# Eight x buffers in the first FFN, later transposes, spread weight sums, later bias additions, and output weights cast in advance

### What is the reference?

```python
def ffn(x, weight):                       # weight 2048 x 2048
    alpha = max(mean(abs(weight)), 1e-8);  w_q = clip(round(weight / alpha), -1, 1)
    beta = max(max(abs(x), axis=-1) / 127, 1e-8);  x_q = clip(round(x / beta), -127, 127)
    return (x_q @ w_q.T) * alpha * beta

def rec(x):                               # D 2048, H 2560, conv of 4 taps, gated scan over time
    left = gelu(x @ Wl + bl)
    u = causal_depthwise_conv(x @ Wr + br, conv_w) + conv_b
    r, i = sigmoid(u @ Wa + ba), sigmoid(u @ Wi + bi)
    log_a = -8 * softplus(-lam) * r
    h[t] = exp(log_a)[t] * h[t-1] + sqrt(1 - exp(2 * log_a))[t] * i[t] * u[t]
    return (left * h) @ Wo + bo

x = x + 0.5 * ffn(layernorm(x), weight)   # x: 8 x 2048 x 2048, one batch element a core
x = x + rec(layernorm(x))
x = x + 0.5 * ffn(layernorm(x), weight)
```

### What does the change do?

- The first FFN has eight x buffers instead of five: three more lie where the raw FFN weights were, and are loaded once those are quantised. Later tiles reuse only the first five.
- The transposes of the normalised tiles are placed later in TensorE's program (`FLIPS`); ScalarE's order follows.
- The sums of the FFN weight are made at pairs 0 to 6 instead of two at each of the pairs 0 to 3, and the bias additions run at pairs 3 to 18 instead of 0 to 15.
- `WO` is cast to bf16 in memory during the gates, in 16 pieces, and the output projection loads from the cast copy; the second gather is issued in one part, after the last weight piece of the first column block.
- Waits at the start of the gates are moved to their first user, the first gate copy goes ahead of a square root, one multiplication of the last gate goes behind the seed addition, and the second gate weight load waits for the last u to come back.

```diff
-NX = (5, 7)
+NX = (8, 7)
+W_SUMS = [(0, 1)] + [(c,) for c in range(2, 8)] + [()] * 12
+FLIPS = {(3, 0, 15): 0, (4, 0, 15): 1, (5, 0, 10): 2, (6, 0, 8): 3, (6, 1, 15): 4, (14, 0, 15): 12,
+         (14, 1, 15): 13, (15, 1, 15): 14}
+FLIPS.update({(j, 1, 15): j - 2 for j in range(7, 14)})
-    x1 = [at("x%d" % i, D, F32, 132 + 8 * i) for i in range(5)]
+    x1 = [at("x%d" % i, D, F32, kb) for i, kb in enumerate((132, 140, 148, 156, 164, 96, 104, 112))]
...
+def x_slot(f, j):
+    return j % 7 if f else j if j < 8 else (j - 8) % 5
...
+    for j in (5, 6, 7):
+        po.wait_ge(S.wqd, 24 + j)
+        load_x(po, M, S, 0, j)
     for j in range(NTL):
         store_x(po, M, S, 0, j)
-        if j + NX[0] < NTL:
-            load_x(po, M, S, 0, j + NX[0])
+        if j < 5:
+            load_x(po, M, S, 0, j + 8)
+        elif 8 <= j < 11:
+            load_x(po, M, S, 0, j + 5)
...
-        if n < NTL:
-            add_bo(n)
-        if n < 4:
-            for c in (2 * n, 2 * n + 1):
-                store_sums(c)
-                if c + 2 < 8:
-                    load_w4(c + 2)
+        if n >= 3:
+            add_bo(n - 3)
+        for c in W_SUMS[n]:
+            store_sums(c)
+            if c + 2 < 8:
+                load_w4(c + 2)
...
     po.wait_ge(S.cv_done, KH)
+    po.wait_ge(S.u_in[2], 64)
     load_wy(1)
     load_wx(1)
     for b in range(2, KH):
         ...
         load_wx(b)
+        if b < 18:
+            k, o = (b - 2) // 4, (b - 2) % 4 * 2560
+            po.dma_start(out=M.s_wo[k][:, o:o + 2560], in_=M.WO[k][:, o:o + 2560]).then_inc(S.wo_cast, 16)
+    po.wait_ge(S.wo_cast, 256)
...
-    po.dma_start(out=M.wo0[1][:, 1280:5120], in_=M.WO[0][:, 6400:10240]).then_inc(S.wo0_ga_in[1], 16)
-    po.wait_ge(S.gt_mm, gate_done(19, P7))
-    for c in (12, 13, 14):
+    po.dma_start(out=M.wo0[1][:, 1280:5120], in_=M.s_wo[0][:, 6400:10240]).then_inc(S.wo0_ga_in[1], 16)
+    po.wait_ge(S.gt_mm, gate_done(19, P4))
+    po.dma_start(out=M.wo0[1][:, 0:1280], in_=M.s_wo[0][:, 5120:6400]).then_inc(S.wo0_ga_in[1], 16)
+    load_gat(1, 0, 12, S.gb_in)
+    for c in range(12, 17):
         load_gat_one(c)
-    po.wait_ge(S.gt_mm, gate_done(19, P3))
-    load_gat_one(15)
-    load_gat_one(16)
-    load_gat(1, 4, 12, S.gb_in)
-    po.wait_ge(S.gt_mm, gate_done(19, P4))
-    po.dma_start(out=M.wo0[1][:, 0:1280], in_=M.WO[0][:, 5120:6400]).then_inc(S.wo0_ga_in[1], 16)
-    load_gat(1, 0, 4, S.gb_in)
...
@@ tensor_program
-        ffn_half(j, 0)
-        if j == 3:
-            flip_zn(0)
-        if j == 4:
-            flip_zn(2)
-        ffn_half(j, 1)
-        flip_zn(1 if j == 3 else j - 1)
+        for h in range(2):
+            ffn_half(j, h)     # after chunk c: if (j, h, c) in FLIPS: flip_zn(FLIPS[j, h, c])
-    pe.wait_ge(S.gb_in, 144)
+    pe.wait_ge(S.gb_in, 128)
@@ scalar_program
+        if kh:
+            copy_p1(1)
         root(kh)
-    copy_p1(1)
@@ vector_program
     v.wait_ge(S.pr_mm, pair_done(NP - 1, P4))
-    v.wait_ge(S.lf2_st, 64)
-    v.wait_ge(S.pr_ev, evac_done(NP - 1, C21))
     v.wait_ge(S.u_in[0], 80)
-    v.wait_ge(S.u_in[1], 64)
     for c in range(6):
+        if c == 2:
+            v.wait_ge(S.u_in[1], 64)
         turned_u(M.tu1[c], M.u[c][:, lo], M.u[c][:, hi])
...
-        if n > 1:
+        if 1 < n < KH - 1:
             times_beta(n - 1, 1, k)
         v.wait_ge(S.gt_mm, gate_done(n, P6))
         v.wait_ge(S.g_p5, n)
         v.tensor_tensor(M.pq[wino_slot(n, P3)][:], M.pq[wino_slot(n, P6)][:], M.gr[0][:],
                         ALU.add).then_inc(S.g_seed, 1)
+        if n == KH - 1:
+            times_beta(n - 1, 1, k)
```

More of the change, by code:

```diff
@@ L247, in declare @@
     M.s_g = dt("s_g", [H, T], BF16, kind="ExternalOutput").ap()
+    M.s_wo = dt("s_wo", [4, 128, 10240], BF16, kind="ExternalOutput").ap()
     M.s_w8 = dt("s_w8", [8, 128, 8192], F8, kind="ExternalOutput").ap()
@@ L355, in allocate @@
     S.wq_st = sem("wq_st")
-    S.x_in = sems("x_in", NX[1])
-    S.x_st = sems("x_st", NX[1])
+    S.x_in = sems("x_in", NX[0])
+    S.x_st = sems("x_st", NX[0])
     S.last_st = sem("last_st")
@@ L419, in allocate @@
     S.wo_in = sems("wo_in", 3)
+    S.wo_cast = sem("wo_cast")
     S.xs_in = sems("xs_in", NXS)
@@ L480, in wf_half, with x_before @@
     return M.wf[c][:, half(h)]
+def x_slot(f, j):
+    return j % 7 if f else j if j < 8 else (j - 8) % 5
 def x_count(f, j):
-    s = j % NX[f]
-    earlier = len(range(s, NTL, NX[0])) if f == 1 and s < NX[0] else 0
-    return 16 * (j // NX[f] + 1 + earlier)
+    s = x_slot(f, j)
+    earlier = sum(x_slot(0, i) == s for i in range(NTL)) if f else 0
+    return 16 * (sum(x_slot(f, i) == s for i in range(j + 1)) + earlier)
+def x_before(f, j):
+    return j - NX[f] if f or j < 13 else j - 5
 def load_x(eng, M, S, f, j):
     src = M.xN if f == 0 else M.s_x2
-    s = j % NX[f]
+    s = x_slot(f, j)
     if j >= NX[f]:
-        eng.wait_ge(S.x_st[s], x_count(f, j - NX[f]))
+        eng.wait_ge(S.x_st[s], x_count(f, x_before(f, j)))
         if f == 0:
-            eng.wait_ge(S.zn_done, j - NX[f] + 1)
+            eng.wait_ge(S.zn_done, x_before(f, j) + 1)
     if f == 1:
@@ L628, in sync_program @@
         turn_xq(1, j)
-    s = 15 % NX[1]
+    s = x_slot(1, 15)
     for k, (a, b) in enumerate(((1024, 2048), (0, 512), (512, 1024))):
@@ L662, in add_bo @@
     def add_bo(j):
-        po.wait_ge(S.x_st[j % NX[0]], x_count(0, j))
+        po.wait_ge(S.x_st[x_slot(0, j)], x_count(0, j))
         po.dma_start(out=M.s_x1[rows(j), :], in_=M.vbo.to_broadcast([128, D]),
@@ L687, in load_w4 @@
             po.wait_ge(S.zn_done, NTL)
-            po.wait_ge(S.x_st[0], x_count(0, 15))
-            po.wait_ge(S.x_st[1], x_count(0, 11))
+            po.wait_ge(S.x_st[0], x_count(0, 13))
+            po.wait_ge(S.x_st[1], x_count(0, 14))
         if c >= 2:
@@ L756, in gpsimd_program @@
     po.wait_ge(S.g_sum, 4 * 18)
-    po.dma_start(out=M.wo0[0][:], in_=M.WO[0][:, 0:5120]).then_inc(S.wo0_ga_in[0], 16)
+    po.dma_start(out=M.wo0[0][:], in_=M.s_wo[0][:, 0:5120]).then_inc(S.wo0_ga_in[0], 16)
     for i in range(3):
@@ L797, in gpsimd_program @@
         po.dma_start(out=M.wo1[i // 2][:, o:o + 2560],
-                     in_=M.WO[1][:, i * 2560:(i + 1) * 2560]).then_inc(S.wo_in[0], 16)
+                     in_=M.s_wo[1][:, i * 2560:(i + 1) * 2560]).then_inc(S.wo_in[0], 16)
     for k, first, apart in ((2, 8, 3), (3, 20, 2)):
@@ L802, in gpsimd_program @@
             o = slice(i * 2560, (i + 1) * 2560)
-            po.dma_start(out=M.wo[k - 2][:, o], in_=M.WO[k][:, o]).then_inc(S.wo_in[k - 1], 16)
+            po.dma_start(out=M.wo[k - 2][:, o], in_=M.s_wo[k][:, o]).then_inc(S.wo_in[k - 1], 16)
     for g in (0, 1):
@@ L853, in ffn_half @@
             mm = ffn_mm(j, h, c, 1)
-        mm.then_inc(S.mm_pair, 1)
+            if c == KD - 1:
+                mm.then_inc(S.mm_pair, 1)
+            if (j, h, c) in FLIPS:
+                flip_zn(FLIPS[j, h, c])
     def wino_product(n, p):
@@ L1142, in center @@
             a.wait_ge(S.xq_done, g)
-        a.activation(out=M.y[f][:], in_=M.x[f][j % NX[f]][:], func=AF.Identity, scale=-1.0,
+        a.activation(out=M.y[f][:], in_=M.x[f][x_slot(f, j)][:], func=AF.Identity, scale=-1.0,
                      bias=mv(M, g, MEAN)).then_inc(S.y_done, 1)
@@ L1154, in spread @@
         a.wait_ge(S.tk_done, j // 4 + 1)
-        a.wait_ge(S.x_in[j % NX[1]], x_count(1, j))
+        a.wait_ge(S.x_in[x_slot(1, j)], x_count(1, j))
         if j:
             a.wait_ge(S.xq_done, 16 + j)
-        a.activation(out=M.y[1][:], in_=M.x[1][j % NX[1]][:], func=AF.Identity, scale=tok(M, NS2, j),
+        a.activation(out=M.y[1][:], in_=M.x[1][x_slot(1, j)][:], func=AF.Identity, scale=tok(M, NS2, j),
                      bias=tok(M, NB2, j)).then_inc(S.v_done, 1)
@@ L1177, in squares @@
             a.wait_ge(S.tz_pe, 2 * j)
-        then(a.activation(out=M.zsc[:], in_=M.x[0][j % NX[0]][:], func=AF.Square, bias=l2(j, NEGM),
+        then(a.activation(out=M.zsc[:], in_=M.x[0][x_slot(0, j)][:], func=AF.Square, bias=l2(j, NEGM),
                           accum_out=l2(j, SSQ)))
@@ L1184, in normalise @@
         then(a.activation(out=l2(j, NB), in_=l2(j, NEGM), func=AF.Identity, scale=l2(j, RS2)))
-        a.activation(out=M.zn[:], in_=M.x[0][j % NX[0]][:], func=AF.Identity, scale=l2(j, RS2),
+        a.activation(out=M.zn[:], in_=M.x[0][x_slot(0, j)][:], func=AF.Identity, scale=l2(j, RS2),
                      bias=l2(j, NB)).then_inc(S.zn_done, 1)
     def zn_out(j):
+        if j == 8:
+            for i in (5, 6, 7):
+                a.wait_ge(S.x_st[i], x_count(0, i))
         for q in range(2):
@@ L1239, in scalar_program @@
     zn_out(0)
[L1240 to L1257, removed]
+    for j in range(5, NTL):
+        rstd(j)
+        center(0, j)
+        squares(j - 4)
+        scale(0, j)
+        normalise(j - 4)
+        zn_out(j - 4)
+    for j in (12, 13, 14):
+        squares(j)
+        normalise(j)
+        zn_out(j)
     squares(15)
```

(18 more changed lines are left out.)

### What does the profiler show before the change?

The page is one execution under the profiler, slowest core; times in us unless marked ns, Lnnn a source line. Parts: engine busy times, 40 slices in busy tenths (PEclk is TensorE's granted clock), DMA queues, the critical chain, the costliest instruction groups (busy, mean ns, idle before and its releaser), DMA issues.

```text
span 1956.0 us, 23894 instructions; the slowest of 8 cores (1926.1 to 1956.0 us)
## 1 busy us (share of the span) xinstructions
PE 1824.8 (93%) x8582; PEld 830.8 (42%) x8582; DVE 1166.4 (60%) x1352; ACT 795.5 (41%) x734; POOL 178.1 (9%) x305
## 2 busy tenths in 40 slices
PE   0589999997999999989999999999995999999998
PEld 0234444443444444434444444444442444444443
DVE  6766662653227777756565665665654656675554
ACT  4678775221223333324656656566560000001110
POOL 2001101242111110000000000000010000000000
PEclk9999999998999999999999999999997999999999
DMA  9667545699876764454343443433378987658763
GB/s 301 211 167 206 171 140 141 117 182 175 138 131 115 133 131 86 127 125 89 80 107 69 93 82 72 91 71 75 77 174 211 220 190 225 192 143 253 225 186 119
DMA packets 144021, 285.58 MB, mean 146 GB/s; under 512 B 70176, under 2 KB 74400, under 8 KB 131616
## 3 DMA queue, kind: packets, MB, share of 16 engines
q0 software_dynamic: 37936, 183.00, 42.8%
q1 hardware_dynamic: 105968, 101.05, 17.9%
HBM read 240.49 MB, written 102.76 MB: 175 GB/s over the span
## 4 chain that ended last, share of the span: by engine, by line
PE 83%; DMA 8%; DVE 3%; ACT 2%; issue 2%; POOL 1%; another core or an unknown queue 0%; SPq 0%; DVEq 0%; ACTq 0%; POOLq 0%
PE pp L1073 28%; PE pp L995 20%; PE pp L1088 13%; PE pp L833 9%; PE pp L882 9%; DMA wf<-WfT 2%; DMA wo<-WO 2%; DMA w<-WP 2%; PE pp L947 1%; PE pp L1008 1%; DVE uacc L1721 1%; DMA u<-s_u 1%; PE pp L902 1%; DMA wr<-s_w 1%; DMA x<-xN 0%
## 5 line engine op out<-in xcount | busy, mean ns | idle before, releaser
L833 PE MATMUL pp<-wq,xqT 128*128 128x512 fp8e4 x1024 | 227.6, 384 | 3.6 <-ACT wq L1234 2.9
L995 PE MATMUL pp<-tz,ws 128*128 128x512 f16 x912 | 203.2, 379 | 2.7 <-DVE pp L1698 2.7
L1073 PE MATMUL pp<-u,wgt 128*128 128x512 bf16 x760 | 171.9, 382 | 3.1 <-ACT pp L1363 3.1
L1073 PE MATMUL pp<-u,gs 128*128 128x512 bf16 x760 | 171.8, 382 | 2.1 <-DVE pp L1865 2.1
L1073 PE MATMUL pp<-tu,gs 128*128 128x512 bf16 x760 | 170.2, 379 | 0.0
L1088 PE MATMUL pp<-wo,gatA 128*128 128x512 bf16 x640 | 141.5, 384 | 20.7 <-DMA wo<-WO 20.7
L833 PEld LDWEIGHTS pp<-wq,xqT 128*128 128x128 f16 x1024 | 100.2, 99 | 124.6 <-issue 9.9
L995 PE MATMUL pp<-z,wv 128*128 128x512 f16 x608 | 139.4, 383 | 12.9 <-DMA w<-WP 12.9
L1088 PE MATMUL pp<-wo,gatB 128*128 128x512 bf16 x640 | 138.6, 379 | 0.0
L995 PEld LDWEIGHTS pp<-tz,ws 128*128 128x128 bf16 x912 | 89.0, 98 | 110.7 <-issue 3.2
L1568 DVE SCALAR_TENSOR_TENSOR z<-pp,tok,z 128x1024 f32<-128x1024 f32 (+1 forms) x57 | 71.9, 1264 | 77.6 <-PE pp L882 77.6
(11 more groups left out here) (174 smaller groups left out, 2493.4 us busy)
## 6 DMA issues: line engine op xcount, KB each, us to landing
wgt<-WG POOLq DMA_DIRECT2D x20, 960.0 KB, 11.3
x<-xN POOLq DMA_DIRECT2D x16, 1024.0 KB, 7.2
wf<-WfT POOLq DMA_DIRECT2D x16, 1024.0 KB, 34.9
s_x<-x POOLq DMA_DIRECT2D x16, 1024.0 KB, 5.5
s_x<-vbo POOLq DMA_DIRECT2D x16, 1024.0 KB, 19.2
xs<-s_x SPq DMA_DIRECT2D x64, 256.0 KB, 6.0
s_x<-xs SPq DMA_DIRECT2D x64, 256.0 KB, 3.9
z<-s_x POOLq DMA_DIRECT2D x16, 1024.0 KB, 6.6
```

Source lines behind the costliest of these rows:

```text
L833: return pe.matmul(p[:, q * 512:(q + 1) * 512], M.xqT[0][j % len(M.xqT[0])][:, c * 128:(c + 1) * 128], M.wqh[h][c][:, q * 512:(q + 1) * 51 ...
L995: mm = pe.matmul(slot[:, q * 512:(q + 1) * 512], left[:, o + c * 128:o + (c + 1) * 128], right[:, m:m + 512], start=(fresh and c == 0), st ...
L1073: mm = pe.matmul(slot[:, k:k + 512], left[:, o + c * 128:o + (c + 1) * 128], right, start=(fresh and c == 0), stop=(c == 9), skip_group_ch ...
```

### How fast was the old version?

| what | before |
|---|---|
| median of 3 runs | 1952.29 us (1951.53 to 1954.57) |
| profiled execution | 1957.48 us, span 1956.0 us, slowest core 0 |
| spans of the eight cores | 1926.1 to 1956.0 us |
| TensorE (PE) matmul busy | 1824.8 us, 93% |
| VectorE, ScalarE, GpSimd busy | 1166.4, 795.5, 178.1 us |
| mean granted TensorE clock, core 0 | 0.984 |
| chain that ended last, by engine | PE 83%, DMA 8%, DVE 3%, ACT 2% |

### What was expected?

TensorE, busy for 93% of the span, was taken to set the end. Terms of 9 + 11 + 2 + 2 + 2 + 1 + 19 + 2 - 3 = 45 us took 1952 to 1907, further clock loss to 1905 us; range 1889 to 1924.

### Did it help?

Run time went up by 0.81%.

| | before | after |
|---|---|---|
| median of 10 runs | 1955.78 us | 1992.97 us (1968.86 to 2297.24) |
| ratio, runs with a lowered clock left out | | 1.0081, 95% interval 1.0055 to 1.0108 |
| profiled execution, core 0 | span 1956.0 us | span 1966.8 us |
| first matmul of the projections, core 0 | 321.8 us | 378.8 us |
| from there to the end, core 0 | 1634.2 us | 1588.0 us |

Slower by 0.8%, about 1972 us. All rows of after are of core 0, whose mean granted clock was 0.985 (0.984 before).

A forecast was written before the change was run, and what follows sets the result against it.

The forecast's parts named there:

- first term: First FFN: the 9.4 us wait for the normalised tile loses 9 us, as x tiles come earlier and transposes move later.
- The other terms: All gains forecast behind the first FFN, in us: 11 + 2 + 2 + 2 + 1 + 19 + 2 - 3.
- the 3 us given back: Output projection: second gather, issued last and wanted about 35 us later, is tight; 3 us taken off the gain.
- Output projection: Start of that stage: 20.7 us wait for the last weight piece nearly goes, 19 us, plus 2 us of clock.
- Projections: Weight tile wait of 12.9 us there loses 11 us, competing traffic being spread or later, plus about 2 us of clock.
- The wait for `u`: Start of the gates: 5.3 us for the stored u loses 2 us, as one weight load no longer competes.
- Gates: First gate copy, freed from a square root, gains 2 of 3.1 us; a multiplication moved at the last gates gains 1.
- The forecast of the other side: Cast reads delay gate weights in most first blocks; late gather and additions each add 20 us: about 1960 us; slower 0.03.

### Why was the prediction wrong?

The kernel was forecast at 1905 us, 50 us faster than before; it came out 0.8% slower, about 1972 us. The main cause is that ScalarE now scales a later tile before it normalises the one that TensorE needs next; of the 55 us that the changed first FFN loses, this order makes about 47. The step of the forecast that failed is its first term: that the normalised tile's wait in the first FFN, 9.4 us, would nearly vanish because the tiles come earlier and each transpose is put later. It grew to 48.5 us, and with the lower clock behind the gaps the first FFN became 57 us longer (first projection matmul at 378.8 us for 321.8 on the profiled core).

**What failed.** The term looked only at when the x tiles arrive and where TensorE's transposes moved. It passed over the order of ScalarE's loop, which the change altered too: the tile four ahead is now scaled before this tile is normalised. The scaling needs that tile's maximum, which VectorE takes only after evacuating the half tile that TensorE is just computing. Normalising thus came to depend on TensorE's next half tile, and TensorE on the normalising: a ring of 18.0 us around 14.7 us of work, which shows as a wait of 3.17 us before one transpose after another. Two runs show it from both sides. Normalising first again, and nothing else, took the changed kernel from about 1972 to 1922.95 us. Scaling first, and nothing else, put into the kernel before cost 44 us on the slowest of cores 0 to 3 (1989.8 against 1945.6 us), with waits of the same 3.17 us.

**The second part of the same loss.** Some 30 of the 48.5 us lie behind tiles 13 to 15, whose buffers are freed only once tiles 8 to 10 are normalised. As that became late, so did their loads (17.7, 6.7 and 6.0 us of wait); the first of these loads also took 17.80 us where the next took 8.31, for a reason that is not shown. Normalising first cut the three waits to 7.9 us. The eight buffers with the old orders and the old transposes took 1915.33 us, against 1916.48 with the whole first FFN as before: buffers are worth nothing that can be measured here. With normalising first, the changed FFN still costs 6.5 us more than the old one; that comes with the later transposes and the rest of ScalarE's order, not separated.

**The clock.** Behind the gaps TensorE fell to the lower of its two levels: the mean granted clock of 150 to 350 us was 0.90, 0.99 before. The wait for the normalised tile and the new one of 5.5 us for a transposed tile add up to 54.0 us after and 9.4 before; the other 12 of the 57 us are work at the lower clock: from its first product to the projections TensorE was busy for 251.9 us, for 240.1 before, with the same 1264 matmuls. At full clock 64 matmuls of 512 columns took 13.81 us, 216 ns each. The Trainium skill, "TensorE: Matmul & The Clock Gate", section "Wait — 56ns, not 53.3ns?", gives 215.7 ns from start to start of such matmuls at 2.4 GHz and 426.7 ns at 1.2 GHz; the first agrees with this trace, and no row here isolates the second.

**What held.** The other terms summed to 36 us, with the 3 us given back. With the first FFN as before, the rest of the change measured 1916.48 us, a ratio of 0.9801 to before, 39 us. That 36 and 39 lie so close is partly luck, since the terms miss in both directions. On the profiled core the stages behind the first FFN became shorter by 14.8 us (projections), 6.9 us (gates) and 23.6 us (output projection), and the rest by 0.9 us.
- Output projection, forecast at 19 us of wait and 2 of clock, less 3: the 20.7 us wait went, the 320 KB piece landed in 11.2 us for 37.2, and the whole second gather, issued last, cost 4.6 and 4.5 us on two of eight cores and nothing on the others. Loading the weights directly again, with the gather in its parts ahead of the last piece, cost about 19 us.
- Projections, 11 us and 2 of clock: the 12.9 us wait went on the profiled core, and the clock behind it was 1.00 for 0.92. But only five of eight cores had that wait before, and with the sums and additions back in their old places the time was level within a few us. The term was right for one core and too large for the time.
- The wait for `u`, forecast to lose 2 us, stayed (5.3 us before, 5.4 after). The forecast had named the likely reason, two late bias additions. With the additions and the weight sums in their old places, and one weight load still held back, no core waited for `u`, and its loads landed in 6.3 us for 11.2.
- Gates, forecast at 2 us for the copy and 1 for the last gate: the 3.1 us wait for the copy and the last gate's 2.1 us both went, and a 2.0 us wait for a sum by VectorE came in the first gate block. The stage took 576.4 us for 583.3; the part that is not waits is clock, which the forecast left out here (0.97 before and 1.00 after from 1400 to 1450 us).

**The forecast of the other side** named the casts, the late gather and the late additions as the way to end slower. None of these was the cause: no wait for a gate weight appeared, the gather cost 4.6 us at most, and the late additions at most kept the wait for `u` at its length. The range, 1889 to 1924 us, and the 94% for faster counted no mishap within the first FFN at all, though that was where most of the reordering took place.

### What carries over to other kernels?

When a diff reorders a loop that runs over several in-order engines, draw the ring before pricing the waits: for each instruction that moved ahead, ask what the engine that feeds it waits for, and whether that leads back to the engine you want to relieve. Add up one turn of it against the work of a period; here 18.0 us against 14.7, and the excess comes again each turn. A buffer that is freed by the step that became late turns the same delay into a late load, so more buffers do not help once that step is behind.

### What was not expected of the hardware?

One group of transfers took about twice as long as others like it. After, the load of x tile 13, the store of another tile (1024 KB each) and a transposing DMA were issued within about a microsecond at 266 us (DMA issues after, core 0, 260 to 290 us):

```profile
x<-xN POOLq DMA_DIRECT2D x1, 1024.0 KB, 17.8
s_x<-x POOLq DMA_DIRECT2D x1, 1024.0 KB, 19.7
xqT<-xq SPq DMA_TRANSPOSE x1, 18.4
```

In the same stretch before, the store and the transposing DMA also started within some 1.5 us of each other, at 264 us, but the load had gone 4.7 us ahead of the store (core 0):

```profile
s_x<-x POOLq DMA_DIRECT2D x2, 1024.0 KB, 5.3
x<-xN POOLq DMA_DIRECT2D x1, 1024.0 KB, 5.7
xqT<-xq SPq DMA_TRANSPOSE x2, 6.6
```

Likewise the transposing DMA at 121 us took 16.4 us to land while the three early x tiles came in, and 6.0 us before. That looks like the price of the three meeting, but the same trace speaks against it: at 189 us a transposing DMA, a load and a store were issued within 1.3 us, in the same order, and landed in half the time (after, core 0, 186 to 191 us):

```profile
x<-xN POOLq DMA_DIRECT2D x1, 1024.0 KB, 8.4
xqT<-xq SPq DMA_TRANSPOSE x1, 9.3
```

Both times five other cores issued the same load within about 2 us. So the meeting of the three alone does not make them slow, on one core or on several, and what did at 266 us stays open.
